# Attention's q, k and V stored by head group and loaded in 7 transfers a group instead of 25, the first group in two pieces

### Which function is being tuned?

```python
q = apply_rope((x @ Wq.T)...)                 # 2 sequences, 16 heads, 2048 tokens, 16 dims
latent = layernorm(x @ Wdkv.T, ln_g, ln_b)
k = apply_rope((latent @ Wuk.T)...)
v = (latent @ Wuv.T)...
scores = jnp.einsum('bhqd,bhkd->bhqk', q, k) / np.sqrt(HEAD_DIM)
scores = jnp.where(causal, scores, -jnp.inf)
out = jnp.einsum('bhqk,bhkd->bhqd', jax.nn.softmax(scores, axis=-1), v)
```

### What was edited?

The scratch tensors are laid out by group: in q and k the 64 rows of a group are ordered by dimension and then by head (the weights and the rope tables are permuted on the host to match), and V is stored as group, partition, tile, so that a group of V is one run of 8 KB per partition. The four heads' tiles of q and of k become one tile each. A group is then loaded with 7 transfers instead of 25 on SyncE's queue. The first group is loaded in two pieces, tokens 0 to 511 and tokens 512 to 2047, q from SyncE's queue and k from ScalarE's, with 12 transfers for each piece; TensorE waits for the first piece before the first unit, and for the second and V before unit 4. The loop over groups on SyncE is unrolled.

```diff
@@ -27,6 +27,7 @@
 NC_ = TB // CH
 W1 = CH + 1
 NH, HD, LAT = 16, 16, 128
+NG = 4
 VW = 32
 NE, DHID = 4, 1024
 SORTED = (NT // 2 + NE - 1) * 2 * P
@@ -1062,7 +1063,7 @@
     qf = [sb(f"la_qf{u}", [P, KD, BLK]) for u in range(2)]
     parts = [sb(f"la_parts{u}", [P, 3, KD, BLK], BF16) for u in range(2)]
     lat, cen, sq, sd, rec, nrm, ln = (sb(f"la_{n}", [P, BLK]) for n in "lat cen sq sd rec nrm ln".split())
-    vt = sb("la_vt", [P, SUB, NH, VW])
+    vt = sb("la_vt", [P, NG, SUB, NH // NG, VW])
     pq = ps("la_pq", [P, 2, KD, BLK])
     pl, pm, pv = ps("la_pl", [P, BLK]), ps("la_pm", [P, BLK]), ps("la_pv", [P, BLK])
     po = ps("la_po", [P, BLK])[:, 0:D]
@@ -1082,7 +1083,7 @@
             pool.memset(vt[:], 0.0).then_inc(ready, 1)
             pool.memset(eps[:], LN_EPS).then_inc(ready, 1)
             pool.wait_ge(ready, 2)
-            pool.memset(vt[:, :, :, HD], 1.0).then_inc(ready, 1)
+            pool.memset(vt[:, :, :, :, HD], 1.0).then_inc(ready, 1)
             pool.sem_inc(lo_done, LO_AHEAD)
             for b in range(B):
                 with pool.Fori(0, NB) as i:
@@ -1105,16 +1106,16 @@
             for b in range(B):
                 with sp.Fori(0, NB) as i:
                     n = b * NB + i
-                    col = bass.ds(b * L + i * BLK, BLK)
+                    col = bass.ds(i * BLK, BLK)
                     for u, name in enumerate(("qs", "ks")):
                         sp.wait_ge(lo_done, n * 2 + u + 1 + LO_AHEAD)
                         for part in range(3):
-                            sp.dma_start(scr[name][part, :, col].rearrange("(k p) t -> p k t", p=P), parts[u][:, part])\
+                            sp.dma_start(scr[name][part, b, :, col].rearrange("(k p) t -> p k t", p=P), parts[u][:, part])\
                               .then_inc(q_st[u], 16)
                         if u == 0:
                             sp.wait_ge(v_out, (n + 1) * SUB)
-                            sp.dma_start(scr["v"][bass.ds(b * L + i * BLK, BLK)].rearrange("(a p) h c -> p a h c", p=P),
-                                         vt[:]).then_inc(v_st, 16)
+                            sp.dma_start(scr["v"][:, :, bass.ds(b * (L // P) + i * SUB, SUB)].rearrange("g p a c -> p g (a c)"),
+                                         vt[:].rearrange("p g a j c -> p g (a j c)")).then_inc(v_st, 16)
             for u in range(2):
                 sp.wait_ge(q_st[u], B * NB * ST)
             sp.wait_ge(v_st, B * NB * 16)
@@ -1176,7 +1177,7 @@
                     act.wait_ge(v_st, n * 16)
                     for a in range(SUB):
                         act.wait_ge(o_mm, n * SUB + a + 1)
-                        act.activation(vt[:, a, :, 0:HD], po.rearrange("p (h c) -> p h c", c=HD), ACT.Copy)\
+                        act.activation(vt[:, :, a, :, 0:HD], po.rearrange("p (g j c) -> p g j c", g=NG, c=HD), ACT.Copy)\
                            .then_inc(v_out, 1)
                     high(0, 2 * n, n)
                     high(1, 2 * n + 1, n)
@@ -1229,8 +1230,8 @@
     sb, ps, sem = alloc
     HQ, QB = 4, L // BLK
     G = B * (NH // HQ)
-    ks = [[sb(f"at_k{p}{j}", [P, L], BF16) for j in range(HQ)] for p in range(2)]
-    qs = [[sb(f"at_q{p}{j}", [P, L], BF16) for j in range(HQ)] for p in range(2)]
+    ks = [sb(f"at_k{p}", [P, HQ, L], BF16) for p in range(2)]
+    qs = [sb(f"at_q{p}", [P, HQ, L], BF16) for p in range(2)]
     vs = [sb(f"at_v{p}", [P, L // P, HQ, VW]) for p in range(2)]
     idb, dsel = sb("at_idb", [P, P], BF16), sb("at_dsel", [P, P])
     later = sb("at_later", [P, 2, P], BF16)
@@ -1249,6 +1250,7 @@
         sem(f"at_{n}") for n in "consts s1 mx cut s_lo t_mm t_out s2 e pv ob b_mm den rec newton on".split())
     ones_in, zeros_in = ([sem(f"at_{n}{p}") for p in range(2)] for n in ("ones", "zeros"))
     q_in = [sem(f"at_q_in{p}") for p in range(2)]
+    first_in = [sem(f"at_first_in{c}") for c in range(2)]
     on_st = [sem(f"at_on_st{u}") for u in range(2)]
 
 
@@ -1257,7 +1259,8 @@
     last_of = {qb: SUB * (qb + 1) * (qb + 2) // 2 - 1 for qb in range(QB)}
     LAG = 21
     LEAD = NU - LAG
-    LOAD = (HQ * 6 + 1) * 16
+    LOAD = 7 * 16
+    PIECES = ((0, BLK), (BLK, L))
 
     E_AHEAD, S1_AHEAD, PV_AHEAD, FREE = 2, 2, NU + 1, 1
 
@@ -1282,34 +1285,51 @@
 
     with nc.Block() as block:
 
+        def group_of(g):
+            b, hq = divmod(g, NH // HQ)
+            return b, slice(hq * HQ * HD, (hq + 1) * HQ * HD)
+
+        def load_heads(eng, g, p, done):
+            b, rows = group_of(g)
+            for s, r in enumerate((0, 3, 5)):
+                part = slice(r * HD, (r + 3 - s) * HD)
+                eng.dma_start(qs[p][part].rearrange("p j t -> p (j t)"),
+                              scr["qs"][s, b, rows].rearrange("(d j) t -> d (j t)", j=HQ)
+                              .unsqueeze(0).broadcast_to([3 - s, HD, HQ * L])).then_inc(done, 16)
+                eng.dma_start(ks[p][part].rearrange("p j t -> p (j t)"),
+                              scr["ks"][0:3 - s, b, rows].rearrange("s (d j) t -> s d (j t)", j=HQ)).then_inc(done, 16)
+
+        def load_piece(eng, name, tile, cols, done):
+            b, rows = group_of(0)
+            for s, r in enumerate((0, 3, 5)):
+                for c in range(3 - s):
+                    eng.dma_start(tile[(r + c) * HD:(r + c + 1) * HD, :, cols[0]:cols[1]],
+                                  scr[name][s if name == "qs" else c, b, rows, cols[0]:cols[1]]
+                                  .rearrange("(d j) t -> d j t", j=HQ)).then_inc(done, 16)
+
+        def load_values(eng, g, p, done):
+            b, hq = divmod(g, NH // HQ)
+            eng.dma_start(vs[p][:].rearrange("p t h c -> p (t h c)"),
+                          scr["v"][hq, :, b * (L // P):(b + 1) * (L // P)].rearrange("p t c -> p (t c)")).then_inc(done, 16)
+
         @block.sync
         def _(sp):
             for tile, name in ((idb, "idb"), (later, "later"), (dsel, "dsel")):
                 sp.dma_start(tile[:], w[name]).then_inc(consts, 16)
-            for b in range(B):
-                cols = slice(b * L, (b + 1) * L)
-                with sp.Fori(0, NH // HQ // 2) as m:
-                    for p in range(2):
-                        hq = 2 * m + p
-                        g = b * (NH // HQ) + hq
-                        sp.wait_ge(pv_mm, g * NU - NU + PV_AHEAD)
-                        for j in range(HQ):
-                            rows = bass.ds(hq * (HQ * HD) + j * HD, HD)
-                            for s, r in enumerate((0, 3, 5)):
-                                part = slice(r * HD, (r + 3 - s) * HD)
-                                sp.dma_start(qs[p][j][part, :],
-                                             scr["qs"][s, rows, cols].unsqueeze(0).broadcast_to([3 - s, HD, L]))\
-                                  .then_inc(q_in[p], 16)
-                                sp.dma_start(ks[p][j][part, :],
-                                             scr["ks"][0:3 - s, rows, cols]).then_inc(q_in[p], 16)
-                        sp.dma_start(vs[p][:], scr["v"][b * L:(b + 1) * L, bass.ds(hq * HQ, HQ), :]
-                                     .rearrange("(t p) h c -> p t h c", p=P)).then_inc(q_in[p], 16)
+            for c, cols in enumerate(PIECES):
+                load_piece(sp, "qs", qs[0], cols, first_in[c])
+            load_values(sp, 0, 0, first_in[1])
+            for g in range(1, G):
+                if g >= 2:
+                    sp.wait_ge(pv_mm, (g - 1) * NU + PV_AHEAD)
+                load_heads(sp, g, g % 2, q_in[g % 2])
+                load_values(sp, g, g % 2, q_in[g % 2])
 
         @block.gpsimd
         def _(pool):
             for p in range(2):
                 for j in range(HQ):
-                    pool.memset(qs[p][j][P - 32:P, :], 0.0).then_inc(zeros_in[p], 1)
+                    pool.memset(qs[p][P - 32:P, j, :], 0.0).then_inc(zeros_in[p], 1)
             pool.sem_inc(on_done, FREE)
             for b in range(B):
                 with pool.Fori(0, NH // HQ) as hq:
@@ -1344,8 +1364,8 @@
                 q0, width = (SUB * qb + a) * P, BLK if kc < qb else (a + 1) * P
                 for j in heads:
                     pe.wait_ge(mx_done, (g * NU + x) * HQ + j - 1 + S1_AHEAD)
-                    last = pe.matmul(p1[j % 2][:, 0:width], qs[p][j][0:6 * HD, q0:q0 + P],
-                                     ks[p][j][0:6 * HD, kc * BLK:kc * BLK + width], start=True, stop=kc < qb)
+                    last = pe.matmul(p1[j % 2][:, 0:width], qs[p][0:6 * HD, j, q0:q0 + P],
+                                     ks[p][0:6 * HD, j, kc * BLK:kc * BLK + width], start=True, stop=kc < qb)
                     if kc == qb:
                         last = pe.matmul(p1[j % 2][:, a * P:width], idb[:], later[:, 0, :], start=False, stop=True)
                     last.then_inc(s1_mm, 1)
@@ -1380,8 +1400,10 @@
             pe.wait_ge(consts, 48)
             pe.wait_ge(ones_in[0], HQ + 1)
             pe.wait_ge(zeros_in[0], HQ)
```

(26 more changed lines are left out.)

### What did one profiled run look like?

The page is one execution under the profiler, slowest core; times in us unless marked ns, Lnnn a source line. Parts: engine busy times, 40 slices in busy tenths (PEclk is TensorE's granted clock), DMA queues, the critical chain, the costliest instruction groups (busy, mean ns, idle before and its releaser), DMA issues. The chain is left out here.

```text
span 3366.7 us, 49972 instructions
## 1 busy us (share of the span) xinstructions
PE 2546.2 (76%) x14969; PEld 1563.1 (46%) x15057; DVE 2124.4 (63%) x3585; ACT 1773.2 (53%) x3626; POOL 1191.5 (35%) x838
## 2 busy tenths in 40 slices
PE   5788637777787777727725999899899999346996
PEld 2333227777777677623311333333333332345885
DVE  6665459999999999174445777677677774230001
ACT  3333388888888884131210666666566667222221
POOL 0101137767776776333540221221222222112111
PEclk9998759989988999868865999999999999757998
DMA  3333366656565654402322010110101100323334
GB/s 129 114 108 133 119 119 119 119 118 118 118 121 115 121 114 80 155 29 91 115 96 78 4 52 8 56 38 23 57 26 34 56 4 6 114 104 105 112 106 138
DMA packets 236437, 292.27 MB, mean 87 GB/s; under 512 B 25488, under 2 KB 179728, under 8 KB 231504
## 3 DMA queue, kind: packets, MB, share of 16 engines
q1 hardware_dynamic: 228592, 271.54, 30.8%
q0 software_dynamic: 7648, 18.40, 1.7%
HBM read 198.10 MB, written 96.77 MB: 88 GB/s over the span
## 5 line engine op out<-in xcount | busy, mean ns | idle before, releaser
L1491 DVE TENSOR_REDUCE at_pmx<-at_p 128x1 f32<-128x512 f32 (+3 forms) x1280 | 724.9, 607 | 306.4 <-PE at_p L1347 149.1
L1470 ACT ACTIVATE at_p<-at_p 128x1024 f32<-128x1024 f32 (+3 forms) x640 | 544.1, 893 | 275.8 <-PE at_p L1413 146.5
L876 POOL TENSOR_TENSOR sc_ring<-sc_ring,sc_ct 128x1024 f32<-128x1024 f32 x256 | 560.2, 2188 | 297.4 <-DVE sc_ring L802 297.4
L829 DVE TENSOR_TENSOR_SCAN sc_ring<-sc_ring,sc_inp 128x1088 f32<-128x1088 f32 x256 | 616.6, 2409 | 0.1
L682 PE MATMUL sc_py<-sc_ring,sc_ident 128*128 128x128 f32 x4096 | 559.3, 294 | 4.5 <-POOL sc_ring L876 4.5
L1347 PE MATMUL at_p<-at_k,at_q 96*128 96x512 bf16 (+3 forms) x1280 | 433.2, 367 | 150.6 <-DMA at_v<-scr_v 76.8
L682 PEld LDWEIGHTS sc_py<-sc_ring,sc_ident 128*128 128x128 f32 x4096 | 521.8, 205 | 5.4 <-POOL sc_ring L876 4.7
L1347 PEld LDWEIGHTS at_p<-at_k,at_q 96*128 96x128 bf16 x1280 | 116.0, 98 | 545.1 <-DVE at_pmx L1491 417.0
L666 PE MATMUL sc_inp<-sc_diag,sc_ut 96*128 96x272 bf16 (+4 forms) x1536 | 184.1, 258 | 242.0 <-DVE sc_ring L829 212.2
L1409 PE MATMUL at_p<-at_q,at_k 128*128 128x512 bf16 (+3 forms) x1193 | 338.4, 349 | 14.5 <-ACT at_p L1470 9.3
L733 ACT ACTIVATE sc_ring<-sc_dl,sc_decay 128x256 f32<-128x256 f32 x768 | 335.9, 499 | 0.0
(11 more groups left out here) (236 smaller groups left out, 3647.2 us busy)
## 6 DMA issues: line engine op xcount, KB each, us to landing
sc_ct<-scr_ct SPq DMA_DIRECT2D x32, 1024.0 KB, 7.1
sc_ut<-scr_ut SPq DMA_DIRECT2D x192, 128.0 KB, 5.5
ex_w<-in_w SPq DMA_DIRECT2D x19, 1024.0 KB, 5.3
sc_diag<-scr_dg SPq DMA_DIRECT2D x192, 68.0 KB, 5.1
scr_ut<-pj_ut SPq DMA_DIRECT2D x24, 512.0 KB, 3.8
scr_zs<-pj_zs SPq DMA_DIRECT2D x8, 1024.0 KB, 4.5
scr_xc<-pj_xc SPq DMA_DIRECT2D x8, 1024.0 KB, 4.8
scr_dl<-pj_dl SPq DMA_DIRECT2D x8, 1024.0 KB, 4.6
```

Of the source, the lines that this page charges most:

```text
L829: dve.tensor_tensor_scan(flat, flat, inp[b][:, 0:WS], 0.0, ALU.mult, ALU.add).then_inc(scan_done, 1)
L876: pool.tensor_tensor(g, g, own, ALU.mult).then_inc(c_done, 1)
L1470: act.activation(pt[n % 2][:, 2 * s:2 * s + 2, dk * P:], p2[s][:, :, dk * P:], ACT.Exp, scale=float(HD) ** -0.5).then_inc(e_done, 1)
L1491: dve.tensor_reduce(pmx[:, qb % 2, a, j, kc:kc + 1], p1[j % 2][:, 0:width], AX.X, ALU.max)\
```

### How long did it take before?

| what | value |
|---|---|
| time, median of 3 runs | 3364.38 us (3359.96 to 3367.28) |
| the profiled execution, its time | 3368.45 us |
| its span | 3366.7 us |
| TensorE (PE) busy | 2546.2 us (76%) |
| VectorE (DVE) busy | 2124.4 us (63%) |
| ScalarE (ACT) busy | 1773.2 us (53%) |
| all idle time of TensorE just before the line of the first scores (L1347) | 150.6 us, of which 76.8 ended by the transfer to at_v |
| attention, first scores to last values | about 1795 to 2863 us |

### What did the forecast say?

Where the change acts, only attention's first load was taken to bound the kernel. Landing at 1769 instead of 1795, plus 9.7 us of maxima done earlier, wins 36 us: 3329 us forecast, range 3316 to 3345.

### Faster or slower?

Faster: a run takes 0.69% less time than it did.

| | before | after |
|---|---|---|
| time, median | 3363.86 us (3359.96 to 3367.28, 4 runs) | 3340.3 us (3339.03 to 3342.53, 4 runs) |
| the profiled execution, its time | 3368.45 us | 3342.53 us |
| its span | 3366.7 us | 3340.8 us |
| all idle time of TensorE just before the first scores' line | 150.6 us | 113.6 us |

The ratio is 0.9931, 95% interval 0.9914 to 0.9948: 23.5 us less, between 17 and 29. The change made the kernel faster by 0.7%. The forecast was 3329 us with a range of 3316 to 3345; the time lies inside it, 11 us above the forecast.

The account below looks back on a forecast made before the run.

Parts of the forecast that it names:

- 76.8 us of idle time that the load ended: Start of attention: TensorE idles 76.8 us until V, the first group's last transfer, lands; each microsecond won should reach the end.
- 36 us won: Start of attention: the whole expected gain, 1795 - 1769 + 9.7 = 36 us.
- scores from about 1749 on: Start of attention: first 0.79 MB arrive by two queues by about 1748, constant-row fills end at 1748.3, then scores start.
- the other 3.4 MB at 1769: First group's remaining load: expected landed at 1769 us, where TensorE had started at 1795.1.
- 9.7 us of maxima: VectorE's work on the first four score units: 16 maxima of 0.6 us, done before TensorE waits for the remaining load.
- two rates: First group's load: at 111 GB/s it lands at 1778, 26 us won; at 200 GB/s at 1762, 43 us.
- its row of small transfers: Attention's first load: said to limit the queue, which ran at 77 and then 111 GB/s with DMA engines 22 to 40% busy.
- V's rows of 512 B cost a third in 8 KB: V's transfer in the first load: 2048 rows of 512 B; in rows of 8 KB it should cost a third of 13.1 us.
- The later loads are hidden before and stay so, and cost what they did: Later groups of attention: loads stay hidden; stores, fills and the operands' strides inside a row cost what they did.
- The feared way to slower: Later groups' big transfers run below 50 GB/s and come late, 5 us in each of seven groups: 3385 us; slower 0.02.

### Why was the prediction right, and where its reasons were wrong?

**The main cause.** The kernel became faster because attention's first load reaches all 16 DMA engines and because TensorE no longer waits for all of it. Before, most transfers of q and k covered 48 or 32 partitions on one side and 3 or 2 copies of 16 rows on the other, and the load ran at a DMA share of 0.19, three engines of 16, at 68 GB/s; TensorE's first scores came 56.2 us after the barrier. The change loads the first group with transfers of 16 partitions: the share is 1.08 at 140 GB/s. With nothing but such transfers put into the old kernel, 49 a group instead of 25, it took 3339.0 us, as fast as the whole change (3340.3). With the new layout but the first group in 7 wide transfers it took 3386.7 us, slower than the 3363.9 before. So what the change is named for, the layout by group and the fewer transfers, gained next to nothing: with the first group spread over all engines but waited for as a whole, the new layout on two queues had its first scores 31.5 us after the barrier, the old one with its 49 transfers on one queue 32.7. Five times as many engines gave twice the rate, not five times.

The Trainium skill, "DMA: Bandwidth & Descriptors", section "Why a DMA increments its semaphore by 16 and not by 1", says that a transfer is split over the largest number of engines up to 16 that divides the slowest dimension of both its sides. By that rule sides of 48 and 3 use 3 engines, sides of 32 and 2 use 2, and sides of 16 and 16 use 16; the shares of 0.19, 0.14 and 1.08 agree.

**"TensorE starts after 76.8 us of idle time that the load ended, and what is won there reaches the end": right.** Measured from the barrier, the exponentials begin at 71.2 us instead of 108.1, so 36.9 us are won at the start.

**"36 us won: scores from about 1749 on, the other 3.4 MB at 1769, and 9.7 us of maxima done in between": right in size, and in part by luck.** From the barrier, the forecast had first scores at 10.1 us and the rest landed at 30.1; measured were 12.6 and 29.5. The maxima of the first four units took 9.2 us and were done before that, though they began only 18.1 us after the barrier: the forecast overlooked that VectorE was still filling the constant rows of the second set of buffers. Loading the first group in one piece, spread in the same way, brought the exponentials to 83.4 us: the early start is worth 12 us of the 36.9. The 1769 itself was an estimate between two rates, not derived, and that it came out is luck: its two reasons were the second queue and V's long rows, which with all the rest of the new layout are worth about 1 us, and it did not name the spread over the engines, which made the rate.

**"It is limited by its row of small transfers, and V's rows of 512 B cost a third in 8 KB": wrong.** Both parts fell. Twice as many transfers were faster, and in the burst behind V's issue 1.1 MB had moved in 5 us at 220 GB/s; the 13.1 us by which the transfer behind it was held is a time of the queue, and the DMA share stayed at 0.14, two engines, for 10 us after V's burst. The rows that the forecast read had the sign of it: a DMA share of 0.22 to 0.40 with a full queue. The 0.40 was the mean of three busy engines and V's burst.

**"The later loads are hidden before and stay so, and cost what they did": wrong by some 5 us.** They are hidden, but each is now issued in 4.5 us instead of 35, and twice in the kernel that burst meets the branch at the end of a loop pass. ScalarE's idle time there went from 5.7 us to 8.4 and 8.7, and the groups with the branch from 134.8 and 134.9 us to 137.3 and 138.0, where the others take 127.7. The time depends on the load at that point: with none the two took 131.9 and 131.4 us (less a wait later in the group), with 49 small transfers issued slowly 131.6 and 131.7, with 7 wide ones 137.3 and 138.0, and with 13 that fill all 16 engines 143.5 and 144.3, ScalarE idling 14.4 and 15.2 us. What is held up is the fetch of instructions: behind the branch a transfer of 8 KB of them had landed 4.3 to 4.7 us after the last output in the two light cases, 10.4 and 10.8 us in the kernel after, and 16.1 and 16.9 us with all engines busy, and ScalarE went on 1.4 to 2.1 us behind it each time. The profile does not say for which engine a fetch is, and no run moved the code. The Trainium skill, "Runtime: NRT & Kernel Launch", section "Instruction fetch mechanics", says that a taken branch outside the fetched window has to wait for a DMA of the target page; these transfers, which come behind the branch and not at the other groups' starts, agree.

**The feared way to slower was nearer than it looked.** It had the later groups' wide transfers below 50 GB/s and late. They ran at 64 GB/s on three engines and were in time; when two of them were started five units later, 22.7 us after the output ahead of them, TensorE waited 15.4 us for each, and the kernel took 3352.3 us. So some 7 us were to spare.

**The sum.** 36.9 us won at the start less 4.5 lost from the exponentials to the last output is 32.4 in attention; the medians differ by 23.5, at most 29 by the interval. Of these 9 us, 6.5 lie outside attention in the two profiled executions: 4.8 ahead of the barrier and 1.7 behind the last output (their spans differ by 25.9). No cause is shown for them. Stages outside attention with the same code differed between kernels of this study by up to 7 us ahead of attention and 10 us behind it, the phase that stores q, k and V took 227.6 us before and 228.5 after, and the four executions of one kernel lay between 3326.5 and 3343.5 us. The forecast of 3329 missed by 11: about 5 of it is the branch, and for the rest no cause is shown; it is within this scatter.

### What carries over to other kernels?

Look at the DMA share while an engine waits for a load: a share near 2/16 or 3/16 with transfers queued means that each uses few engines, and cutting them so that both sides have an outer size of 16 helps more than making them fewer and longer (here it doubled the rate). Load what the first step needs as a piece of its own. Keep dense bursts of loads away from the place where a loop of long code branches back, but only as far as their own deadline allows. Not tried here: the first group in two pieces together with later loads issued as the 49 small transfers, which had the cheaper branch.

### What was not expected of the hardware?

- 7 transfers of 256 KB to 1 MB, those of q and k with rows of 16 KB, were slower (first scores 66.4 us after the barrier) than 25 with rows of 4 KB (56.2) and far slower than 49 (32.7). Behind the 7 the next group's loads were already in the queue, which may be part of it.
- 16 busy DMA engines moved 140 GB/s of q and k where 3 moved 68.
- A branch back in the loops cost 4 us with no load beside it (131.9 against 127.7 us), 7 before the change, 10 after it, and 16 to 17 with all DMA engines busy.
- The granted clock fell to its lower level (0.50, 1.2 GHz) at the branch, while TensorE idled some 3 us, and it did so before the change too. In the kernel after, TensorE's matmuls had ended at 2071.26 us, the clock was 1.00 up to 2072.4 and 0.50 from there to 2085.4. The end of the idle time, and the stretch (PEclk is the third number from the end; it is 1.00 in the stretch from 2089.41 us shown above):

```profile
2074.36 0.61 PE L1367 MATMUL at_p<-at_k,at_q 96*128 96x512 bf16 x1 [3.10 <-issue]
```

```profile
2074.41:2084.41 10.00, 6.07 (x24) 2.85 (x26) 3.16 (x6) 2.71 (x3) 6.99 (x8) 0.50 0.81 156
```

and in the kernel before:

```profile
2107.56 0.61 PE L1347 MATMUL at_p<-at_k,at_q 96*128 96x512 bf16 x1 [3.14 <-issue]
```

```profile
2107.72:2117.72 10.00, 8.80 (x41) 3.66 (x41) 3.77 (x9) 3.56 (x4) 6.83 (x8) 0.53 0.30 99
```
